# The closing sum of a top-6 expert layer: choices read in halves, three of them added by TensorE in PSUM

## Chip, cores and metric

The kernel runs on one core of one Trainium2 chip. The metric is the device time of one execution in microseconds (us), the median of several. Lines named L... are lines of the kernel before.

## What is computed

One transformer block on 1024 tokens of width 256 (batch 4, sequence 256), float32. Cut to what matters:

```python
x = layernorm(x + attn(x))                      # gated linear recurrence in chunks of 64
# feed-forward part, T = 1024 tokens, E = 64 experts of I = 176, K = 6 choices a token
probs = softmax(x @ gate_w.T); w, idx = top_k(probs, 6); w = w / sum(w)
h = silu(einsum('th,eih->tei', x, experts_w1))
y = einsum('tei,ehi->teh', h, experts_w2)
routed = sum over the token's 6 choices k of  w[t, k] * y[t, idx[t, k]]
shared = (silu(g) * u) @ shared_down.T          # g, u from shared_gate_up
out = layernorm(x + routed + shared)
```

The change concerns two places: how the queue that loads the gathered rows learns how long it has to wait, and the sum over the six choices with the last layer norm.

## The kernel before, in words

All is written engine by engine, in a fixed order; the engines meet at semaphores. SP (SyncE) issues nearly all transfers, POOL (GpSimd) the indirect ones.

**Scatter and gather of the rows.** After each quarter of the tokens has chosen its experts, POOL scatters the tokens' rows (`x1`, width 272) into `rows_dram`, one 128-row slot block for each expert: one indirect transfer for each token tile and choice (`spread`, L387), 48 in all, with a semaphore `scattered[k]` for each choice. A pair of experts is one step j of 32. SP loads its 256 rows with `load_rows(j)` (L285), ahead of which `wait_slots(j)` waits until enough of the scatter has landed: choices 0 and 1 wholly, choices 2 to 5 up to a count that depends on the data. VectorE works out these counts (`count_ends`, `near_n`, L1075), and SP reads them as one word for each choice into a register and takes it apart (`load_need`, L297 and L300). Before, the words of choices 2 and 3 are read at j = 0, ahead of the waits for choices 0 and 1, and those of choices 4 and 5 at j = 2, behind the issue of the first two row loads. TensorE turns the first rows (`turn_x(0)`, L850) behind the last product of the shared experts (`shared_down`, L748), whose sums VectorE takes over in `add_shared` (L1090).

**Expert steps.** For each expert TensorE computes the hidden rows (L865, L872) and the output rows (L879, L885, in PSUM banks 4 to 7), ScalarE weighs them into one of eight buffers (`weigh_y`, L582), and POOL scatters them by an indirect transfer (`put_rows`, L425) into `part_dram`, which holds one row for each token and choice; it signals `put[e % 8]`. `landed` counts the experts whose rows have landed: ScalarE counts the first 56, TensorE the last 8, as the very last thing on its queue, behind `y_copied` of all experts.

**The closing sum.** `base` (128 partitions x 8 token tiles x 256, so 2048 columns; `flat` is its flat view) holds the residual and the shared experts' sum. SP reads the six choices back from `part_dram` into six SBUF buffers `parts[k]` of 1 MB each (L359): choices 0 to 3 each wait for a count of landed experts, choice 4 waits for the puts of experts 55 to 62, choice 5 for that of expert 63. Choice 5 alone is read in two halves of 512 KB, with a semaphore for each. ScalarE copies choice 0 into PSUM banks 0 to 3 (L605), VectorE adds these to `base` (L1221, four instructions of 512 columns), then choices 1 to 4 in one instruction of 2048 columns each (L1226), as they land. The rest goes by four groups g of two token tiles (512 columns): `last_add(g)` adds choice 5 (L1232), takes the moments (L1234, L1236); ScalarE takes the root (L609); `scale(g - 1)` of VectorE (L1242, L1243) follows in its queue behind `last_add(g)`; ScalarE scales each token tile (L614; VectorE the very last one, L1253), and SP stores it (L366). The second half of the tokens is groups 2 and 3.

Of the kernel before, what the change touches and what calls it, by code (L numbers as in the profile page):

```python
# [10 lines left out]
ALU = mybir.AluOpType  # L11
# [9 lines left out]
E, I, K = 64, 176, 6  # L21
# [17 lines left out]
U = 8  # L39
# [17 lines left out]
EARLY = 4  # L57
# [17 lines left out]
def build(nc, x_tok, x_t, w_in, w_out, gate, w1, w2, gu, down, const, out):  # L75
# [4 lines left out]
    with ExitStack() as ctx:  # L80
# [3 lines left out]
        def sem(name):  # L84
            return ctx.enter_context(nc.semaphore(name))

        bank = [ctx.enter_context(nc.psum_tensor(f"bank{i}", [P, 512], F32)) for i in range(8)]
# [50 lines left out]
        TD = TT * D  # L138
        parts = [xtok[:].rearrange("p t d -> p (t d)"), xT[:].rearrange("p b c s -> p (b c s)"),
                 win[:].rearrange("p k c n -> p (k c n)")[:, 0:TD], hsh[:].rearrange("p n t -> p (n t)")[:, 0:TD],  # L140
                 shared_mem[:, 3 * U * D:3 * U * D + TD]]
# [27 lines left out]
        ident = cst[:, C_ID:C_ID + P]  # L169
# [56 lines left out]
        landed = sem("landed")  # L226
        w_ready = [sem(f"w_ready{u}") for u in range(WP)]
        xg_ready = [sem(f"xg_ready{u}") for u in range(UP)]
        put = [sem(f"put{u}") for u in range(U)]
# [14 lines left out]
        over_added = sem("over_added")  # L244
        over_step = sem("over_step")
        sp_turn = sem("sp_turn")
        parts_loaded = [sem(f"parts_loaded{i}") for i in range(7)]
        sum_ready = sem("sum_ready")
        parts_used = sem("parts_used")
        fvar_ready = sem("fvar_ready")  # L250
        fstd_ready = sem("fstd_ready")
# [9 lines left out]
        def _(sp):  # L261
# [33 lines left out]
            def load_need(k):  # L295
                lowest = sum(1 << FIELD * g for g in range(len(NEAR)))
                word = sp.value_load(near_n[8 + k:9 + k, 0:1], min_val=lowest, max_val=lowest * (ALL // ONE))  # L297
                for g in range(len(NEAR)):
                    field = word << FIELD if g == 0 else word >> FIELD * (g - 1)
                    need[k, g] = sp.to_reg(field & (15 * ONE))  # L300

            def wait_slots(j):

                if j == 0:
                    sp.wait_ge(near_known, 1)
                    load_need(2)
                    load_need(3)
                    for k in range(2):
                        sp.wait_ge(scattered[k], ALL)
                if j == 2:  # L310
                    load_need(4)
                    load_need(5)
                if j in NEAR:
                    for k in range(2, min(2 * j + 2, K)):
                        sp.wait_ge(scattered[k], need[k, NEAR.index(j)])
                if j == NEAR_END:
                    for k in range(2, K):
                        sp.wait_ge(scattered[k], ALL)

            for j in range(UP):  # L320
                wait_slots(j)
                load_rows(j)
            for j in range(UP, E // 2):
                sp.wait_ge(xt_ready, j - UP + 1)
                sp.wait_ge(found_ready, (2 * (j - UP) + 1) // G + 1)
                wait_slots(j)
                load_rows(j)
                if WP - 2 <= j + 2 < E // 2:
                    if j + 2 < WP:
                        sp.wait_ge(sh_y_used, TT)  # L330
                    else:
                        sp.wait_ge(ymm_ready, j + 2 - WP + 1)
                    load_weights(j + 2)
# [12 lines left out]
            rows = part_dram.rearrange("(k p t) d -> k p (t d)", k=K, p=P)  # L346
            sp.wait_ge(far_known, 1)
            sp.wait_ge(ymm_ready, E // 2 - WP + 4)
            far_e = [sp.value_load(far_n[k:k + 1, 0:1], min_val=1, max_val=E) for k in range(EARLY)]
            for k in range(K):  # L350
                if k < EARLY:
                    sp.wait_ge(landed, far_e[k])
                else:

                    for e in range(E - K + k - (U - 1 if k == EARLY else 0), E - K + k + 1):
                        sp.wait_ge(put[e % U], 16 * (e // U + 1))
                for h in range(2 if k == K - 1 else 1):
                    n = TD // 2 if k == K - 1 else TD
                    sp.dma_start(parts[k][:, h * n:(h + 1) * n], rows[k][:, h * n:(h + 1) * n]  # L359
                                 ).then_inc(parts_loaded[k + h], 16)  # L360
            for t in range(TT):
                if t < TT - 1:
                    sp.wait_ge(fin_ready, t + 1)
# [261 lines left out]
        def _(pe):  # L625
# [313 lines left out]
            for u in range(U):  # L939
                pe.wait_ge(put[u], 16 * (E // U))  # L940
                pe.sem_inc(landed, 1)

        @block.vector
        def _(dve):
            v = nc.vector
            steps = [0]

            def link(ins):

                steps[0] += 1  # L950
                ins.then_inc(dstep, 1)
                dve.wait_ge(dstep, steps[0])
# [244 lines left out]
            with dve.If(over_n > 0):  # L1197
# [9 lines left out]
                with dve.Fori(0, E // 2) as n:  # L1207
                    for i in range(2):
                        e = bass.ds(n * 2 + i, 1)
# [6 lines left out]
            flat = base[:].rearrange("p t d -> p (t d)")  # L1216

            for q in range(TT // TB):
                dve.wait_ge(sum_ready, q + 1)
                c = slice(q * 512, (q + 1) * 512)  # L1220
                ins = v.tensor_tensor(flat[:, c], flat[:, c], bank[q][:], ALU.add)  # L1221
            link(ins)
            dve.wait_ge(put_issued, 1)
            for k in range(1, K - 1):
                dve.wait_ge(parts_loaded[k], 16)
                v.tensor_tensor(flat, flat, parts[k], ALU.add).then_inc(parts_used, 1)  # L1226
                dve.wait_ge(parts_used, k)

            def last_add(g):
                dve.wait_ge(parts_loaded[K - 1 + g // 2], 16)  # L1230
                c = slice(g * TB * D, (g + 1) * TB * D)
                link(v.tensor_tensor(flat[:, c], flat[:, c], parts[K - 1][:, c], ALU.add))  # L1232
                for i in range(TB):
                    link(v.bn_stats(bst[:, i, :], base[:, g * TB + i, :]))  # L1234
                for i in range(TB):
                    ins = v.bn_aggr(fmv[:, g * TB + i, :], bst[:, i, :])  # L1236
                ins.then_inc(fvar_ready, 1)

            def scale(g):
                r = fstd[:, g * TB:(g + 1) * TB]  # L1240
                dve.wait_ge(fstd_ready, g + 1)
                link(v.reciprocal(r, r))  # L1242
                v.scalar_tensor_tensor(fshift[:, g * TB:(g + 1) * TB], fmv[:, g * TB:(g + 1) * TB, 0], -1.0, r,  # L1243
                                       ALU.mult, ALU.mult).then_inc(scale_ready, 1)

            for g in range(TT // TB):
                last_add(g)
                if g > 0:
                    scale(g - 1)
# [69 lines left out]
```

## Time and profile before

| | us |
|---|---|
| median of 3 runs | 275.8 (273.49 to 277.2) |
| the profiled execution, its own time | 277.19 |
| its span in the profile | 275.4 |
| TensorE busy | 209.1 (76%) |
| VectorE busy | 122.1 (44%) |
| POOL busy | 123.2 (45%) |
| ScalarE busy | 100.1 (36%) |

The span runs from the first to the last recorded instruction; the time of an execution is 1.8 us longer than the span here. PE is TensorE's matmul side and PEld its weight load, DVE is VectorE, ACT is ScalarE; SPq is SP's queue, whose records of transfers are the issues. Starts are counted from the start of the span. The granted clock is a share of TensorE's full 2.4 GHz: 1.00 is that, 0.50 is 1.2 GHz.

### The profile page before, as it was taken

Reading aid. Unit: us, or ns where it says so; the run is one execution under the profiler, and the core shown is the slowest. Engines: PE = TensorE matmul, PEld = TensorE weight load, DVE = VectorE, ACT = ScalarE, POOL = GpSimd, SP = SyncE. Lnnn points to the kernel's source line nnn. Section 1 sums busy time; section 2 is a strip of 40 time slices with the busy share of each in tenths; the row PEclk is TensorE's granted clock in tenths of the full one; section 3 lists DMA queues with packets and bytes.
Section 4 is the critical chain, followed back from the end, with each engine's and each line's share of the span. In section 5 each row is a group of like instructions: output and inputs, shape, how many; then the busy total and the mean of one; then the engine's idle time right before and its main releaser. Section 6 shows DMA issues by size and latency. Waiting matters only on the chain.

```text
span 275.4 us, 4127 instructions
## 1 busy us (share of the span) xinstructions
PE 209.1 (76%) x1365; PEld 167.9 (61%) x1365; DVE 122.1 (44%) x382; ACT 100.1 (36%) x202; POOL 123.2 (45%) x124
## 2 busy tenths in 40 slices
PE   2999998883969797038999999999999989580000
PEld 2876887772847675036788888888888767350000
DVE  1337899949664450014633333333333211106794
ACT  2153787483255401000123333333333332244024
POOL 3051053757757377710143455555555557443000
PEclk9999999997797999658999999999999999886555
DMA  7999999998323227430689999999999653166904
GB/s 253 378 433 428 427 395 377 405 410 314 118 82 127 102 100 250 150 126 4 198 300 384 378 385 369 341 368 385 360 386 383 225 174 116 46 207 224 399 36 152
DMA packets 30216, 73.63 MB, mean 267 GB/s; under 512 B 4600, under 2 KB 15466, under 8 KB 28528
## 3 DMA queue, kind: packets, MB, share of 16 engines
q1 hardware_dynamic: 24240, 57.72, 57.2%
q0 software_dynamic: 5376, 14.56, 14.0%
q10 hardware_dynamic: 576, 1.05, 1.0%
q8 instruction: 13, 0.21, 0.3%
q14 instruction: 11, 0.09, 0.1%
HBM read 46.70 MB, written 28.70 MB: 274 GB/s over the span
## 4 chain that ended last, share of the span: by engine, by line
PE 55%; DVE 16%; another core or an unknown queue 10%; issue 6%; DMA 6%; ACT 4%; POOL 1%; ACTq 0%; DVEq 0%; SPq 0%; POOLq 0%
PE bank L879 10%; PE bank L865 9%; PE bank L631 7%; PE bank L885 7%; PE bank L872 6%; PE bank L850 5%; PE bank L730 5%; DMA shared_mem<-part_rows 3%; PE bank L748 3%; DMA xT<-x_t 2%; DMA part_rows<-shared_mem,rid 1%; DVE bst L1234 1%; ACT shared_mem L582 1%; DVE base L1232 1%
## 5 line engine op out<-in xcount | busy, mean ns | idle before, releaser
L425 POOL DMA_INDIRECT part_rows<-shared_mem,rid x64 | 62.3, 973 | 70.6 <-ACT shared_mem L582 56.5
L387 POOL DMA_INDIRECT slot_rows<-x,slot x48 | 49.1, 1022 | 27.4 <-DVE slot L1059 13.9
L1189 DVE COPY shared_mem<-bank 128x512 f32<-128x512 f32 x32 | 21.9, 687 | 73.8 <-PE bank L850 63.4
L574 ACT ACTIVATE shared_mem<-bank 128x384 f32<-128x384 f32 x32 | 15.5, 490 | 88.9 <-PE bank L872 64.1
L631 PE MATMUL bank<-xT,win 128*128 128x256 f32 x160 | 39.3, 403 | 4.9 <-DMA xT<-x_t 4.9
L631 PEld LDWEIGHTS bank<-xT,win 128*128 128x128 f32 x160 | 31.7, 202 | 10.9 <-DMA xT<-x_t 4.9
L582 ACT ACTIVATE shared_mem<-bank,wts 128x256 f32<-128x256 f32 x64 | 25.4, 475 | 9.7 <-PE bank L885 9.4
L730 PE MATMUL bank<-x1T,guw 128*128 128x256 f32 (+1 forms) x96 | 25.6, 418 | 3.3 <-DVE hsh L1085 2.8
L879 PE MATMUL bank<-w2s,shared_mem 128*128 128x256 f32 x96 | 24.0, 387 | 5.2 <-ACT shared_mem L574 3.0
L865 PE MATMUL bank<-shared_mem,w1s 128*128 128x128 f32 x192 | 24.9, 282 | 1.2 <-DVE shared_mem L1189 1.2
L865 PEld LDWEIGHTS bank<-shared_mem,w1s 128*128 128x128 f32 x192 | 23.4, 197 | 2.1 <-issue 2.0
L748 PE MATMUL bank<-downw,hsh 128*128 128x256 f32 (+1 forms) x48 | 13.8, 444 | 13.2 <-DVE base L1090 13.2
L730 PEld LDWEIGHTS bank<-x1T,guw 128*128 128x128 f32 (+1 forms) x96 | 18.5, 201 | 7.9 <-issue 4.2
L879 PEld LDWEIGHTS bank<-w2s,shared_mem 128*128 128x128 f32 x96 | 17.1, 190 | 8.6 <-issue 4.7
L748 PEld LDWEIGHTS bank<-downw,hsh 128*128 128x128 f32 (+1 forms) x48 | 10.6, 226 | 15.4 <-issue 13.6
L850 PE MATMUL bank<-cst,xg 128*128 128x128 f32 x128 | 18.1, 280 | 0.4 <-DVE shared_mem L1189 0.4
L850 PEld LDWEIGHTS bank<-cst,xg 128*128 128x128 f32 x128 | 13.6, 141 | 6.1 <-issue 6.1
L885 PE MATMUL bank<-w2s,shared_mem 48*128 48x256 f32 x96 | 15.0, 420 | 0.0
L872 PE MATMUL bank<-shared_mem,w1s 128*48 128x128 f32 x192 | 13.9, 282 | 0.0
L872 PEld LDWEIGHTS bank<-shared_mem,w1s 128*48 128x48 f32 x192 | 9.9, 123 | 4.8 <-issue 4.6
L379 POOL TENSOR_TENSOR shared_mem<-shared_mem 128x512 f32<-128x512 f32 x2 | 2.9, 1470 | 21.6 <-ACT shared_mem L487 12.5
L1085 DVE TENSOR_TENSOR hsh<-sg,bank 128x256 f32<-128x256 f32 (+1 forms) x12 | 5.0, 414 | 14.4 <-PE bank L730 8.4
(147 smaller groups left out, 272.7 us busy)
## 6 DMA issues: line engine op xcount, KB each, us to landing
slot_rows<-xg SPq DMA_DIRECT2D x1, 10752.0 KB, 33.6
xg<-slot_rows SPq DMA_DIRECT2D x32, 336.0 KB
w2s<-w SPq DMA_DIRECT2D x24, 384.0 KB
w1s<-w SPq DMA_DIRECT2D x24, 352.0 KB
hsh<-w SPq DMA_DIRECT2D x4, 384.0 KB
hsh<-w SPq DMA_DIRECT2D x4, 352.0 KB
win<-w_in SPq DMA_DIRECT2D x5, 256.0 KB, 7.0
xT<-x_t ACTq DMA_DIRECT2D x4, 256.0 KB, 5.7
```

What stands on the lines that cost most here:

```text
L387: nc.gpsimd.indirect_dma_start(rows_dram, bass.IndirectOffsetOnAxis(ap=slot[:, n:n + 1], axis=0), x1[:, t, :], None, bounds_check=last_slo ...
L425: nc.gpsimd.indirect_dma_start(part_dram, bass.IndirectOffsetOnAxis(ap=rid[:, e:e + 1], axis=0), ysb[:, e % U, :], None, bounds_check=last ...
L582: nc.scalar.activation(ysb[:, e % U, :], bank[4 + e % 4][:, 0:D], ACT.Copy, scale=wts[:, e:e + 1]).then_inc(y_copied, 1)
L631: last = mm(out[:, c2 * S:(c2 + 1) * S], win[:, kind, c, c2 * P:(c2 + 1) * P], xT[:, b, c, :], start=(c == 0), stop=(c == DC - 1))
L730: last = mm(bank[1 + 2 * part + u % 2][0:m, 0:t1 - t0], guw[:, c, col:col + m], x1T[:, c, t0:t1], start=(c == 0), stop=(c == DC - 1))
L748: last = mm(bank[6 + t % 2][:, 0:D], hsh[0:m, n, t * P:(t + 1) * P], downw[0:m, n, :], start=(n == 0), stop=(n == 2))
L850: last = tp(bank[j % 2][:, i * D + c * P:i * D + (c + 1) * P], xg[:, (2 * j + i) % U, c * P:(c + 1) * P], ident)
L865: mm(bank[2 + j % 2][:, i * P:(i + 1) * P], w1r[j % WP][:, w:w + IA], xgT[:, j % UP, i * D + c * P:i * D + (c + 1) * P], start=(c == 0), s ...
L872: last = mm(bank[2 + j % 2][i * ODD:i * ODD + IB, 2 * P:3 * P], w1r[j % WP][:, w + IA:w + I], xgT[:, j % UP, i * D + c * P:i * D + (c + 1) ...
L879: mm(bank[4 + (2 * j + i) % 4][:, 0:D], hT[:, j % UP, i * P:(i + 1) * P], w2r[j % WP][:, i * D:(i + 1) * D], start=True, stop=False)
L885: last = mm(bank[4 + (2 * j + i) % 4][:, 0:D], hT[r, j % UP, 2 * P:3 * P], w2r[j % WP][r, 2 * D:3 * D], start=False, stop=True)
L1189: v.tensor_copy(xgT[:, j % UP, :], bank[j % 2][:, 0:2 * D]).then_inc(xt_copied, 1)
```

## The change

- SP reads all four words of needs (choices 2 to 5) at j = 0; the reading at j = 2 is gone.
- Choices 2, 3, 4 and 5 are each read in two halves of the columns (tokens' groups 0 and 1, then 2 and 3), 512 KB each. SP issues choices 0 and 1 whole and the first halves of 2 to 5, with the waits that the whole ones had, and behind them the second ("late") halves of 2 to 5, with no further wait. Ten transfers in place of seven.
- TensorE, behind its counts of the last landed experts, multiplies the late halves of choices 2, 3 and 4 by the identity into PSUM banks 6 and 7 and lets PSUM accumulate: six matmul statements of 128 x 128 by 128 x 512, float32, choice by choice. The last one of each bank raises `late_ready`.
- VectorE adds choice 1 whole as before, the first halves of choices 2, 3 and 4 by instructions of 1024 columns, then groups 0 and 1 as before; ahead of `last_add` of groups 2 and 3 it waits for `late_ready` and adds the bank to `base` (512 columns).

```diff
                 if j == 0:
                     sp.wait_ge(near_known, 1)
-                    load_need(2)
-                    load_need(3)
+                    for k in range(2, K):
+                        load_need(k)
                     for k in range(2):
                         sp.wait_ge(scattered[k], ALL)
-                if j == 2:
-                    load_need(4)
-                    load_need(5)
...
-            for k in range(K):
-                if k < EARLY:
-                    sp.wait_ge(landed, far_e[k])
-                else:
-
-                    for e in range(E - K + k - (U - 1 if k == EARLY else 0), E - K + k + 1):
-                        sp.wait_ge(put[e % U], 16 * (e // U + 1))
-                for h in range(2 if k == K - 1 else 1):
-                    n = TD // 2 if k == K - 1 else TD
-                    sp.dma_start(parts[k][:, h * n:(h + 1) * n], rows[k][:, h * n:(h + 1) * n]
-                                 ).then_inc(parts_loaded[k + h], 16)
+            for h in range(2):
+                for k in range(2 if h else 0, K):
+                    if h == 0 and k < EARLY:
+                        sp.wait_ge(landed, far_e[k])
+                    elif h == 0:
+
+                        for e in range(E - K + k - (U - 1 if k == EARLY else 0), E - K + k + 1):
+                            sp.wait_ge(put[e % U], 16 * (e // U + 1))
+                    c = slice(0, TD) if k < 2 else slice(h * TD // 2, (h + 1) * TD // 2)
+                    sp.dma_start(parts[k][:, c], rows[k][:, c]).then_inc(parts_late[k] if h else parts_loaded[k], 16)
...
+            for k in range(2, K - 1):
+                pe.wait_ge(parts_late[k], 16)
+                for q in range(2, 4):
+                    last = mm(bank[4 + q][:], ident, parts[k][:, q * 512:(q + 1) * 512], start=(k == 2), stop=(k == K - 2))
+                    if k == K - 2:
+                        last.then_inc(late_ready, 1)
...
-            for k in range(1, K - 1):
-                dve.wait_ge(parts_loaded[k], 16)
-                v.tensor_tensor(flat, flat, parts[k], ALU.add).then_inc(parts_used, 1)
-                dve.wait_ge(parts_used, k)
+            dve.wait_ge(parts_loaded[1], 16)
+            v.tensor_tensor(flat, flat, parts[1], ALU.add).then_inc(parts_used, 1)
+            dve.wait_ge(parts_used, 1)
+
+            def add_half(k, h):
+                dve.wait_ge((parts_loaded, parts_late)[h][k], 16)
+                c = slice(h * TD // 2, (h + 1) * TD // 2)
+                link(v.tensor_tensor(flat[:, c], flat[:, c], parts[k][:, c], ALU.add))
...
+            for k in range(2, K - 1):
+                add_half(k, 0)
             for g in range(TT // TB):
+                if g >= 2:
+                    dve.wait_ge(late_ready, g - 1)
+                    c = slice(g * 512, (g + 1) * 512)
+                    link(v.tensor_tensor(flat[:, c], flat[:, c], bank[4 + g][:], ALU.add))
                 last_add(g)
```

## Rows read from the trace of the kernel before

**Rows 1.** The page: busy time, TensorE's granted clock and DMA in 40 slices
```profile
PE 209.1 (76%) x1365; PEld 167.9 (61%) x1365; DVE 122.1 (44%) x382; ACT 100.1 (36%) x202; POOL 123.2 (45%) x124
...
PEclk9999999997797999658999999999999999886555
DMA  7999999998323227430689999999999653166904
```

**Rows 2.** The chain that ended last, from 244 us: start, length, what
```profile
248.66 3.58 DMA part_rows<-shared_mem,rid
...
252.32 8.38 DMA shared_mem<-part_rows
...
260.80 2.30 DVE base L1226
...
263.13 0.70 DVE base L1232
...
272.27 0.49 ACT base L614
```

**Rows 3.** Timeline from 225 us: issues of the reads, TensorE's last matmul, VectorE's adds
```profile
245.91 0.70 PE L885 MATMUL bank<-w2s,shared_mem 48*128 48x256 f32 x4
...
249.75 0.32 SPq L359 DMA_DIRECT2D win<-part_rows  x1
250.11 1.46 SPq L359 DMA_DIRECT2D hsh<-part_rows  x1
...
251.12 2.29 DVE L1226 TENSOR_TENSOR base<-base,xT 128x2048 f32<-128x2048 f32 x1 [0.62 <-DVE base L1221]
...
254.90 0.80 SPq L359 DMA_DIRECT2D x<-part_rows  x2
...
264.94 0.66 DVE L1232 TENSOR_TENSOR base<-base,x 128x512 f32<-128x512 f32 x1
...
266.96 0.68 DVE L1232 TENSOR_TENSOR base<-base,x 128x512 f32<-128x512 f32 x1
...
269.01 0.69 DVE L1232 TENSOR_TENSOR base<-base,x 128x512 f32<-128x512 f32 x1
```

**Rows 4.** DMA issues: KB each, median us from issue to landing
```profile
win<-part_rows SPq DMA_DIRECT2D x1, 1024.0 KB, 4.9
hsh<-part_rows SPq DMA_DIRECT2D x1, 1024.0 KB, 8.1
...
x<-part_rows SPq DMA_DIRECT2D x2, 512.0 KB, 7.5
out<-base SPq DMA_DIRECT2D x8, 128.0 KB, 1.7
```

**Rows 5.** Stretches of the reading: busy by engine, PEclk, DMA share, GB/s
```profile
251.00:253.00 2.00, 0.00 (x0) 0.00 (x0) 1.88 (x1) 0.00 (x0) 0.03 (x1) 0.50 0.85 297
...
255.60:258.20 2.60, 0.00 (x0) 0.00 (x0) 1.45 (x1) 0.00 (x0) 0.00 (x0) 0.50 1.01 388
258.20:260.70 2.50, 0.00 (x0) 0.00 (x0) 2.29 (x1) 0.00 (x0) 0.00 (x0) 0.50 0.99 411
```

**Rows 6.** L748 and L1221 by line: count, ns min/median/max, first and last start
```profile
L748 PE MATMUL bank<-downw,hsh x48: 377/379/766, 89.2 to 126.1; 128*128 128x256 f32 x32, 96*128 96x256 f32 x16
...
L1221 DVE TENSOR_TENSOR base<-base,bank x4: 677/678/686, 248.0 to 249.8; 128x512 f32<-128x512 f32 x4
```

**Rows 7.** L748 in two stretches: PE busy, PEld busy, PEclk, DMA share, GB/s
```profile
105.10:108.20 3.10, 2.76 (x12) 2.28 (x12) 1.00 0.81 202
121.20:126.70 5.50, 5.34 (x12) 3.87 (x12) 0.53 0.00 0
```

**Rows 8.** All engines around TensorE's restarts, columns as in rows 5
```profile
66.90:71.80 4.90, 4.84 (x18) 4.32 (x19) 4.48 (x8) 0.87 (x2) 3.99 (x4) 0.50 0.39 147
71.80:74.00 2.20, 2.20 (x12) 1.78 (x11) 0.56 (x2) 1.41 (x2) 1.59 (x3) 1.00 0.21 78
...
121.30:126.30 5.00, 4.99 (x12) 4.00 (x13) 0.62 (x2) 0.00 (x0) 0.00 (x0) 0.50 0.00 0
126.30:127.00 0.70, 0.70 (x13) 0.51 (x11) 0.31 (x1) 0.00 (x0) 0.00 (x0) 0.93 0.00 0
...
252.00:275.30 23.30, 0.00 (x0) 0.00 (x0) 16.52 (x33) 4.80 (x11) 0.00 (x0) 0.50 0.57 219
```

**Rows 9.** Row loads, words and TensorE's wait for VectorE, 96 to 130 us
```profile
103.71 0.37 SPq L285 DMA_DIRECT2D xg<-slot_rows  x1
106.08 10.40 SPq L285 DMA_DIRECT2D xg<-slot_rows  x3
...
L297 SPq TENSOR_LOAD <-near_n x4: 16/398/709, 98.9 to 109.4; - x4
...
121.31 5.34 PE L748 MATMUL bank<-downw,hsh 128*128 128x256 f32 x12 [13.18 <-DVE base L1090]
...
126.72 0.64 PE L850 MATMUL bank<-cst,xg 128*128 128x128 f32 x4
```

More of the change, by code:

```diff
@@ L246, in build @@
         sp_turn = sem("sp_turn")
-        parts_loaded = [sem(f"parts_loaded{i}") for i in range(7)]
+        parts_loaded = [sem(f"parts_loaded{k}") for k in range(K)]
+        parts_late = [sem(f"parts_late{k}") for k in range(K)]
         sum_ready = sem("sum_ready")
+        late_ready = sem("late_ready")
         parts_used = sem("parts_used")
@@ L1223, in _ @@
             dve.wait_ge(put_issued, 1)
-            for k in range(1, K - 1):
-                dve.wait_ge(parts_loaded[k], 16)
-                v.tensor_tensor(flat, flat, parts[k], ALU.add).then_inc(parts_used, 1)
-                dve.wait_ge(parts_used, k)
+            dve.wait_ge(parts_loaded[1], 16)
[5 more added lines that the diff above has]
+                link(v.tensor_tensor(flat[:, c], flat[:, c], parts[k][:, c], ALU.add))
             def last_add(g):
-                dve.wait_ge(parts_loaded[K - 1 + g // 2], 16)
+                dve.wait_ge((parts_loaded, parts_late)[g // 2][K - 1], 16)
                 c = slice(g * TB * D, (g + 1) * TB * D)
```

## The prediction

> **What bounds the kernel now.** I read the page first [rows 1]: TensorE is busy 76% of the span, VectorE 44%, but in the last three slices TensorE does nothing and its granted clock is at half, while DMA is nearly full and then idle. The change is in that tail, so the averages say little. The chain of waits [rows 2] gives its order: the last indirect put of the chain lands at 252.2, the read of choice 4 lands 8.4 us after its issue at 252.32, VectorE adds it, and from 263.13 to the end only VectorE's groups, a ScalarE scale and a store are left. The timeline [rows 3] shows the two resources side by side. VectorE adds choice 1 from 251.12 to 253.4 and then is nearly never idle; the reads are issued from 249.75 to 255.7, and keep the queues full until about 263 [rows 4, 5]. So reads and adds are nearly in balance up to 263.1, after which VectorE alone decides: its groups start at 263.13, 264.94, 266.96 and 269.01 [rows 2, 3], so a group costs 1.8 to 2.05 us. TensorE's last matmul is over at 246.6 [rows 3]; it is free, but cold.
>
> The other place is around 100 us [rows 9]: TensorE waits 13.2 us for VectorE up to 121.3, and first uses a gathered row at 126.7.
>
> **The words of needs.** SP reads four words between 98.9 and 109.4 whichever way; the change only puts the last two ahead of the first row load, issued at 103.71 before. Their price there has no row of its own. From below it is nothing or a small gain (the third row load no longer waits for them). From above, the three row loads from the second on span 10.4 us with these two words among them, so the words cost at most some 9 us. The first load is then issued by 113 and, a few us later, has landed by 116; its user TensorE comes at 126.7, so some 10 us of cover are left. Queued behind on SP are only row loads, and the scatter on POOL doesn't wait for them. I take 0. Were TensorE's wait of 13.2 us not there, its first use would be near 113.5 and the words would cost up to 2.5 us.
>
> **Which reads land when.** Choice 2's first half is issued at 249.75 as before. A whole choice took 4.9 us there; at 297 to 411 GB/s [rows 5] half of it is 1.3 to 1.8 us less, so it lands near 253. Choice 3's first half is issued by 251.6 and choice 4's at 252.32; each is 0.5 MB, so they land near 254.4 and 255.7. Choice 5's first half must still wait for the last put and is issued at 254.90, with little ahead of it. A store of 128 KB takes 1.7 us [rows 4], of which 0.3 is data, so 1.4 is fixed; with 1.3 for 512 KB it lands near 257.7. The late halves go out 0.4 us apart (0.80 for two issues, rows 3) behind it, and lie in the queues one behind the other: 0.52 MB at 400 GB/s, 1.27 us each. So late choice 2 lands at 259.0, 3 at 260.2, 4 at 261.5, 5 at 262.8. SP issues ten transfers in place of seven, 1.2 us more, all before it has a store to issue. The stores of groups 0 and 1 now start near 262 and meet only the end of the reads.
>
> That queued reads do not each pay the 1.4 us is seen from the stretches: the DMA share is 1.01 and 0.99 across the ends of two transfers [rows 5]. The Trainium skill (DMA: Bandwidth & Descriptors, Anatomy of one DMA) gives every transfer a fixed cost of about 2 us, mostly its completion, and would warn against cutting six reads into ten. It is a rival below if it were serial; the trace puts it beside the next transfer's data.
>
> **VectorE, first half.** Choice 1 ends at 253.4. An add of 2048 columns takes 2.29 us and one of 512 takes 0.68 [rows 3, 6], so one of 1024 is 1.22. Three of them, with 0.03 between, run from 253.45 to 257.2, their reads just ahead of them. Group 0 starts at 257.75 when choice 5's first half has landed, against 263.13 before; group 1 at 259.55; both are done at 261.6. This is the gain so far: 5.4 us of VectorE's time, 3.2 of it adds given to TensorE, the rest the order of the reads. It counts only if groups 2 and 3 can follow.
>
> **TensorE.** It is queued behind nothing but its last landing counts, and starts when late choice 2 lands, 259.05. One statement is two records (48 records for 24 statements at L748, rows 6). Twelve records of 256 columns take 2.76 us at the full clock and 5.34 at half [rows 7], so 0.23 and 0.445 each. Columns double, records per statement stay two: 0.92 or 1.78 us a statement. The trace has no statement of 512 columns in float32; from below it could be nothing beyond the landing of choice 4 (bank 6 ready 0.9 after 261.5), from above 1.78 throughout. Which clock? It is 0.50 for all of 252 to 275 with TensorE idle [rows 8], so it starts at half. In two restarts of before, from 66.9 and from 121.3, with TensorE busy nearly all the time, the clock came back after 4.9 and 5.0 us [rows 8]. Its data are there (choice 3 at 260.2, the first pair ends at 262.6), so it will be busy all the time here too, and I take 5.0: 2.8 statements at 1.78 by 264.05, the other 3.2 at 0.92. The fifth statement, bank 6, ends at 266.0, the sixth, bank 7, at 266.95.
>
> **VectorE, second half.** It idles from 261.6 to 266.1. Behind its wait stand last_add(2) and also scale(1), for which ScalarE and the stores of tiles 2 and 3 wait; these are early compared with the end. Then: bank 6 added 0.70 (0.68 at L1221, rows 6), last_add(2) and scale(1) 2.05, bank 7 added 0.70, so last_add(3) starts at 269.55. Before it was 269.01. What follows is the same in number and kind, so the tail is +0.5 us. The adds that were removed from VectorE come back as its wait for a cold TensorE. The break-even is bank 6 ready at 265.5, which with these durations is a clock that comes back 3.9 us after the start.
>
> **Sum.** 277.19 of the profiled execution, + 0 for the words, + 0.5 for the tail: 277.7. The median shown is 1.4 below that execution, so the forecast is 275.8 + 0.5 = 276.3.
>
> **Rivals.**
> A. The forecast, the clock coming back in the middle: 276.3, with its own range 275 to 277.5. Chance 0.45.
> B. Slower: TensorE stays at half clock for all six statements, because pauses between the choices' landings keep it from being busy enough. Bank 6 is ready at 259.05 + 5 x 1.78 = 267.95, last_add(3) starts at 271.45: +2.4, 278.2. For it: the clock is low at the start, and the work is short. Against: two restarts that recovered in 5 us. It decides from the moment that bank 6 comes later than 265.5. Chance 0.2.
> C. Faster: TensorE is quicker than I sum, by an earlier clock or by cheaper wide matmuls. At 0.92 throughout, bank 6 is ready at 263.65 and the tail is -1.9; at the landing bound it is -3.1. So near 273.3. Against: no restart in the trace had the full clock that soon after a long idle time. Chance 0.15.
> D. Slower: each read pays its 1.4 us serially, so halves land 2.7 us apart: late choice 5 at 268.5, which last_add(2) needs; last_add(3) starts at 271.25, +2.2, 278.0. Against: the DMA share above. Chance 0.04.
> E. The words change the stretch around 110 us: if SP's early reading lets row loads go together and half of TensorE's 13.2 us of waiting goes, 270. Nothing in the rows links them, since TensorE waits for VectorE there. Chance 0.07.
> F. The early words delay the first rows past their cover, up to 2.5 us and with B some 281. Chance 0.04.
> G. The edit does what it says but nothing moves, since the stores or ScalarE turn out to set the end: 275.8. Chance 0.05; against it, the chain has them for the last us only.
>
> **Numbers.** Two per cent of 275.8 is 5.5 us, about what a measurement of this kernel can tell from no change; only E reaches it on one side and F on the other. Faster 0.07, within 0.88, slower 0.05. The range takes in B, C and half the spread of the runs shown (273.49 to 277.2): 272.6 to 279.0.
>
> **What would show it.** Right: group 0 starts near 257.8; six statements of TensorE, twelve records, from 259, the first near 0.9 us a record and the last near 0.45, with the clock rising near 264; VectorE idle some 4.5 us ahead of the bank 6 add, released by TensorE; the words cause no new wait of TensorE for rows. Wrong: a wait of VectorE that ends with a transfer in place of a matmul, late halves landing more than 1.5 us apart, the clock rising before 262.9 or never, or TensorE's wait ahead of 121 us changed by more than 2 us.

## The result, and the profile after

| | before | changed |
|---|---|---|
| median of 26 executions each, us | 276.39 | 278.72 (275.02 to 283.7) |
| the profiled execution, us | 277.19 | 278.98 |
| its span, us | 275.4 | 277.2 |
| start of TensorE's last expert record (L885), us | 246.23 | 244.67 |
| from there to the end of the span, us | 29.2 | 32.5 |

The ratio to before is 1.0065, with a 95% interval of 1.0032 to 1.0097: a loss of some 1.8 us. It leaves out the executions more than 1.5% above the fastest of their kernel, which the medians hold, and so is smaller than theirs. The last row of the table says more than the spans. Up to the last expert matmul only the reading of the words differs, and that part happened to be 1.6 us shorter in this execution; the tail is 3.3 us longer. From here on, "in the tail" means counted from the start of that last expert record, so that executions can be laid over each other.

The page, TensorE's busy time and granted clock in 40 slices, against [rows 1]:

```profile
PE   2999998874969794067999999999999986930360
...
PEclk9999999998989999559999999999999999785586
```

TensorE works once more near the end, and its clock comes back only there. The chain from 244 us, against [rows 2]:

```profile
248.38 5.71 DMA part_rows<-shared_mem,rid
...
254.47 6.13 DMA win<-part_rows
...
260.64 6.62 PE bank L946 x10
...
267.29 0.70 DVE base L1263
```

Before, choice 4's read and VectorE's adds stood here. Now it is the late half of choice 2 (`win`), then TensorE's six statements (L946), then VectorE. The timeline, against [rows 3] (L1238 adds a half, L1263 a bank, L1243 choice 5):

```profile
253.66 1.22 DVE L1238 TENSOR_TENSOR base<-base,win 128x1024 f32<-128x1024 f32 x1 [1.82 <-DMA win<-part_rows]
254.11 0.32 SPq L359 DMA_DIRECT2D x<-part_rows  x1
254.47 0.43 SPq L359 DMA_DIRECT2D win<-part_rows  x1
...
258.61 0.69 DVE L1243 TENSOR_TENSOR base<-base,x 128x512 f32<-128x512 f32 x1 [0.97 <-DMA x<-part_rows]
...
260.64 3.78 PE L946 MATMUL bank<-win,cst 128*128 128x512 f32 x4 [15.60 <-DMA win<-part_rows]
...
266.23 1.88 PE L946 MATMUL bank<-shared_mem,cst 128*128 128x512 f32 x4
...
267.29 0.69 DVE L1263 TENSOR_TENSOR base<-base,bank 128x512 f32<-128x512 f32 x1 [4.76 <-PE bank L946]
...
270.78 0.69 DVE L1243 TENSOR_TENSOR base<-base,x 128x512 f32<-128x512 f32 x1
```

Group 0 starts at 258.61, which is 13.9 us in the tail against 16.9 before: VectorE did gain time, 3.0 us where the forecast had 5.4. It then waits 4.76 us for TensorE, and the last group's add starts 26.1 us in the tail, against 22.8 before [rows 3]. The first four records take 3.78 us, the last four 1.88. Stretches of the same trace, columns as in [rows 5]:

```profile
248.70:254.10 5.40, 0.00 (x0) 0.00 (x0) 2.96 (x3) 0.58 (x1) 0.77 (x2) 0.50 0.82 232
254.10:258.50 4.40, 0.00 (x0) 0.00 (x0) 3.24 (x3) 0.00 (x0) 0.00 (x0) 0.50 0.95 323
...
260.60:264.80 4.20, 4.16 (x5) 1.85 (x6) 1.79 (x7) 1.58 (x4) 0.00 (x0) 0.50 0.77 304
264.80:267.30 2.50, 2.50 (x7) 1.14 (x6) 0.01 (x1) 0.00 (x0) 0.00 (x0) 1.00 0.06 21
```

The clock is at 1.2 GHz for the first 4.2 us of TensorE's work and at 2.4 GHz after. The reads are slower than before: 232 GB/s from the issue of choice 2's first half to the last put's landing, and 323 in the next 4.4 us. The kernel before in about the same two stretches:

```profile
250.20:254.90 4.70, 0.00 (x0) 0.00 (x0) 2.73 (x3) 0.64 (x1) 0.83 (x2) 0.50 0.92 311
254.90:260.20 5.30, 0.00 (x0) 0.00 (x0) 4.04 (x2) 0.00 (x0) 0.00 (x0) 0.50 0.99 393
```

The first of them begins 0.45 us behind the issue of choice 2's read; from the issue on it is 287 GB/s.

Around 110 us, against [rows 9]:

```profile
110.84 21.26 SPq L287 DMA_DIRECT2D xg<-slot_rows  x7
...
119.92 5.26 PE L747 MATMUL bank<-downw,hsh 128*128 128x256 f32 x12 [13.17 <-DVE base L1097]
...
125.25 0.63 PE L849 MATMUL bank<-cst,xg 128*128 128x128 f32 x4
```

The first row load goes out at 110.84 in place of 103.71, and TensorE's wait is the same to 0.01 us: the delay lay under it.

### The profile page after: what moved, and what is told of

It is laid out like the page before. It is cut to its first block, busy times and chain, and to the rows that moved or that the text cites. A ratio compares the mean times of both kernels' runs of the same rounds, so it can differ in the third digit from the quotient of the medians.

```text
span 277.2 us, 4158 instructions
## 1 busy us (share of the span) xinstructions
PE 214.9 (78%) x1377; PEld 169.7 (61%) x1377; DVE 120.4 (43%) x384; ACT 100.2 (36%) x202; POOL 123.1 (44%) x124
## 3 DMA queue, kind: packets, MB, share of 16 engines
q0 software_dynamic: 5376, 14.56, 13.9%
## 4 chain that ended last, share of the span: by engine, by line
PE 56%; DVE 15%; another core or an unknown queue 10%; issue 6%; DMA 6%; ACT 4%; POOL 1%; ACTq 0%; SPq 0%; DVEq 0%; POOLq 0%
PE bank L878 10%; PE bank L864 9%; PE bank L884 7%; PE bank L630 7%; PE bank L871 6%; PE bank L849 5%; PE bank L729 5%; PE bank L747 3%; PE bank L946 2%; DMA win<-part_rows 2%; DMA part_rows<-shared_mem,rid 2%; DMA xT<-x_t 2%; ACT shared_mem L581 1%; DVE shared_mem L987 1%
## 5 line engine op out<-in xcount | busy, mean ns | idle before, releaser
L386 POOL DMA_INDIRECT slot_rows<-x,slot x48 | 49.0, 1020 | 26.8 <-issue 13.4
L630 PE MATMUL bank<-xT,win 128*128 128x256 f32 x160 | 38.5, 397 | 5.1 <-DMA xT<-x_t 5.1
L630 PEld LDWEIGHTS bank<-xT,win 128*128 128x128 f32 x160 | 31.1, 198 | 10.8 <-DMA xT<-x_t 5.1
L864 PEld LDWEIGHTS bank<-shared_mem,w1s 128*128 128x128 f32 x192 | 23.4, 197 | 2.1 <-issue 2.1
L747 PE MATMUL bank<-downw,hsh 128*128 128x256 f32 (+1 forms) x48 | 13.8, 442 | 13.2 <-DVE base L1097 13.2
L747 PEld LDWEIGHTS bank<-downw,hsh 128*128 128x128 f32 (+1 forms) x48 | 10.6, 226 | 15.4 <-issue 13.5
L849 PEld LDWEIGHTS bank<-cst,xg 128*128 128x128 f32 x128 | 13.6, 141 | 6.1 <-issue 6.1
L946 PE MATMUL bank<-win,cst 128*128 128x512 f32 x4 | 3.8, 1101 | 15.6 <-DMA win<-part_rows 15.6
L871 PE MATMUL bank<-shared_mem,w1s 128*48 128x128 f32 x192 | 13.9, 282 | 0.0
L1092 DVE TENSOR_TENSOR hsh<-sg,bank 128x256 f32<-128x256 f32 (+1 forms) x12 | 5.0, 414 | 18.7 <-remote 14.9
```

The lines of the kernel that those rows point to most:

```text
L386: nc.gpsimd.indirect_dma_start(rows_dram, bass.IndirectOffsetOnAxis(ap=slot[:, n:n + 1], axis=0), x1[:, t, :], None, bounds_check=last_slo ...
L630: last = mm(out[:, c2 * S:(c2 + 1) * S], win[:, kind, c, c2 * P:(c2 + 1) * P], xT[:, b, c, :], start=(c == 0), stop=(c == DC - 1))
L747: last = mm(bank[6 + t % 2][:, 0:D], hsh[0:m, n, t * P:(t + 1) * P], downw[0:m, n, :], start=(n == 0), stop=(n == 2))
L849: last = tp(bank[j % 2][:, i * D + c * P:i * D + (c + 1) * P], xg[:, (2 * j + i) % U, c * P:(c + 1) * P], ident)
L864: mm(bank[2 + j % 2][:, i * P:(i + 1) * P], w1r[j % WP][:, w:w + IA], xgT[:, j % UP, i * D + c * P:i * D + (c + 1) * P], start=(c == 0), s ...
L871: last = mm(bank[2 + j % 2][i * ODD:i * ODD + IB, 2 * P:3 * P], w1r[j % WP][:, w + IA:w + I], xgT[:, j % UP, i * D + c * P:i * D + (c + 1) ...
```

## The experiments

Each has its ratio to the kernel before with the 95% interval, from executions on one chip. The tail is from one profiled execution each. Landings are those of the read's last part in the trace. The last four columns are us in the tail.

| kernel | ratio | choice 5's first half: issued, landed | last read landed | last add | end of span |
|---|---|---|---|---|---|
| before | | 8.7, 15.8 | 17.0 | 22.8 | 29.2 |
| changed | 1.0065 | 9.4, 13.9 | 19.8 | 26.1 | 32.5 |
| e6, changed again | 1.0129 (1.0072 to 1.0187) | 10.1, 13.7 | 20.1 | 26.1 | 32.5 |
| e1, words alone | 0.9997 (0.9952 to 1.0042) | 9.3, 15.9 | 17.1 | 22.9 | 29.3 |
| e2, VectorE adds late halves | 0.9971 (0.9914 to 1.0028) | 7.7, 13.9 | 19.0 | 23.6 | 30.0 |
| e3, TensorE kept busy | 1.0087 (1.0043 to 1.0131) | 8.1, 13.4 | 19.1 | 23.9 | 30.3 |
| e4, two choices on TensorE | 1.0034 (0.9986 to 1.0082) | 8.7, 13.1 | 19.2 | 23.8 | 30.2 |
| e5, adjacent halves | 1.0066 (1.0007 to 1.0125) | 9.3, 17.6 | 18.8 | 24.6 | 31.0 |
| e7, late halves in the gap | 1.0058 (0.9998 to 1.0117) | 7.6, 17.1 | 19.6 | 24.4 | 30.7 |
| e8, contiguous halves | 0.9964 (0.9906 to 1.0022) | 8.1, 13.6 | 18.7 | 23.4 | 29.7 |
| e9, 2 and 3 whole, on TensorE | 0.9935 (0.9899 to 0.9971) | 8.7, 14.3 | 17.0 | 21.7 | 28.1 |
| e12, 2 and 3 whole, on VectorE | 0.9968 (0.9928 to 1.0009) | 7.9, 15.6 | 18.2 | 23.0 | 29.4 |
| e10, quarters | one execution, 278.83 us | 10.8, 17.9 | 19.1 | 24.9 | 31.3 |
| e11, by partitions | one execution, 284.31 us | 9.4, 22.4 | 23.6 | 29.7 | 36.1 |

e5 to e8 ran on a slower chip, on which the kernel before had a median of 281.69 us; ratios compare within a chip. The front, up to the last expert record, took 242.7 to 247.6 us in the profiled executions of the other chips, though the kernels differ there in the words at most. That spread is larger than most effects here, and it is why the tail is read beside the ratio. How far one profile can be trusted for the tail is seen from the changed kernel and e6: 32.5 us twice, although the fronts were 244.7 and 252.3. The tail is still not the time: e9 and e12 have the same reads, and their last one landed 1.2 us apart; and the change of the tail and that of the ratio part by up to 1.7 us, either way (e2: tail 0.9 us longer than before, time 0.8 us shorter; e3: tail 1.1 us longer, time 2.4 us). What the front adds to that was not found.

**e1: the words alone.**

```diff
-                    load_need(2)
-                    load_need(3)
+                    for k in range(2, K):
+                        load_need(k)
...
-                if j == 2:
-                    load_need(4)
-                    load_need(5)
```

> The kernel before with only the four words of needs read at j = 0. Theory 1 (words are hidden, the tail carries the whole loss): ratio to before within 0.3% of 1, TensorE's wait ahead of the last four shared products stays at 13.2 us, and its first use of a row stays at about 5.5 us behind that wait's end; the first row load is issued some 7 us later than the 103.71 of before. Rival (words carry the loss): the time rises by 1.5 to 2.5 us, about 0.6 to 0.9%, and TensorE waits for rows or its 13.2 us grow.

No effect: 0.9997, the first row load at 110.3 us, TensorE's wait 13.19 us. The words are not the cause, though the interval would hide 1.2 to 1.3 us either way.

**e6: the changed kernel again.**

> The changed kernel once more, on the chip of the others of this call: a ratio of 1.006 to 1.009 and the same tail (32.5 us from the start of the last expert matmul to the end of the span, within 0.7). It shows how far one profile speaks for the kernel.

The tail repeats. The ratio on this other chip, 1.0129, is above what was expected, though its interval meets that of the first comparison. The sign is safe; the two ratios put the size at 0.65 and 1.3%.

**e2: VectorE adds the late halves**, TensorE has no part.

```diff
-            for k in range(2, K - 1):
-                pe.wait_ge(parts_late[k], 16)
...
+                if g == 2:
+                    for k in range(2, K - 1):
+                        add_half(k, 1)
```

> The changed kernel without TensorE's share: the late halves of choices 2, 3 and 4 are added by VectorE, 1024 columns each, between groups 1 and 2. Theory 1 (the cold TensorE is what VectorE waits for): VectorE ends group 1 as in the changed kernel, spends 3 x 1.25 = 3.75 us on the adds in place of 4.8 us of waiting and 2 x 0.7 of bank adds, so the start of the last add, counted from TensorE's last expert matmul, comes 2.5 us earlier than in the changed kernel and some 0.7 us earlier than before; ratio to before 0.995 to 1.000. Rival (the reads in halves are what costs, TensorE's matmuls only sit in their shadow): VectorE waits for the late half of choice 4 or 5 and the ratio stays at 1.005 or more.

Last add 2.5 us earlier than in the changed kernel, as expected, and the time followed: 0.9971, whose interval ends just below the start of the changed kernel's. But the last add is 0.8 us later than before and not 0.7 earlier; e8, with the same adds, has it at 23.4. The timeline shows where the rest is.

```profile
253.37 1.22 DVE L1231 TENSOR_TENSOR base<-base,win 128x1024 f32<-128x1024 f32 x1 [0.38 <-DMA win<-part_rows]
...
256.25 1.23 DVE L1231 TENSOR_TENSOR base<-base,hsh 128x1024 f32<-128x1024 f32 x1 [1.66 <-DMA hsh<-part_rows]
...
258.52 1.23 DVE L1231 TENSOR_TENSOR base<-base,shared_mem 128x1024 f32<-128x1024 f32 x1 [1.05 <-DMA shared_mem<-part_rows]
```

VectorE waits 3.1 us for three first halves that the forecast had just ahead of it. TensorE's wait is one part of the loss; the reads are the other.

**e3: TensorE kept busy** between its last expert and the first late half, by 49 bf16 products of 512 columns into bank 4, whose result is not used.

```diff
+            def keep_clock(n):
+                for i in range(n):
+                    mm(bank[4][:], ones[:], mask[:].rearrange("p t e -> p (t e)"), start=True, stop=True)
...
+                if u >= 4:
+                    keep_clock((8, 1, 8, 8)[u - 4])
                 pe.wait_ge(put[u], 16 * (E // U))
                 pe.sem_inc(landed, 1)
+            keep_clock(24)
```

> The changed kernel with TensorE kept busy between its last expert and the first late half by 49 bf16 products of 512 columns into bank 4, spread between its waits for the last puts. Their result is not used. Theory 1 (the clock is what the six statements cost): granted clock 1.00 at their start, 0.92 us a statement, bank 6 ready 4.6 us after the first late half lands in place of 6.6, so 2.0 us less than the changed kernel, ratio to before 0.998 to 1.001. Rival (what is late are the reads, and the clock would have been hidden by choice 4's landing): bank 6 comes within 0.5 us of where it was. A second rival: the added products delay the counts of landed experts, and with them the reads of choices 2 and 3, by up to 1 us.

```profile
254.68 9.03 PE L940 MATMUL bank<-mask,ones 128*128 128x512 bf16 x39
...
263.55 1.88 PE L953 MATMUL bank<-win,cst 128*128 128x512 f32 x4
...
268.04 0.69 DVE L1270 TENSOR_TENSOR base<-base,bank 128x512 f32<-128x512 f32 x1 [2.96 <-PE bank L953]
```

Theory 1 held in the tail. The first four records take 1.88 us in place of 3.78, bank 6 is ready 4.5 us after TensorE's first statement in place of 6.6, and the tail is 2.2 us shorter. The added products ran 0.8 us too long: choice 2's late half had landed at 262.71. The second rival fell too: choice 2 was issued 3.5 us in the tail, as before. The expected ratio of 0.998 to 1.001 was missed, at 1.0087. In this profile the front took 247.6 us, 3.0 more than in the changed kernel's, so its tail's gain does not show in its time; nor does it in the ratio of all twelve executions. What the clock costs is thus shown in the tail and not in the time. Whether the front is longer by chance or through the added code is open.

**e4: two choices on TensorE**, choice 4's late half on VectorE behind group 1.

```diff
-            for k in range(2, K - 1):
+            for k in range(2, K - 2):
                 pe.wait_ge(parts_late[k], 16)
...
+                if g == 2:
+                    add_half(K - 2, 1)
```

> The changed kernel with only choices 2 and 3 given to TensorE (four statements); the late half of choice 4 is added by VectorE in its idle time behind group 1. Theory 1: bank 6 is ready with the third statement, some 4.5 us after the first late half lands (3 x 1.78 less the recovery of the clock) in place of 6.6, so 2.1 us earlier; VectorE's 1.25 us for choice 4 lies in its wait. Ratio to before 0.998 to 1.001. Rival (late halves bound): VectorE waits for the late half of choice 4 or 5 for as long as it had waited for the bank, and nothing is gained.

The tail is 2.3 us shorter than the changed kernel's, as expected. VectorE waits 0.8 us for choice 4's late half and then 1.2 for bank 6: here TensorE's clock came back 5.2 us after its start and not 4.2. The tail is still 1.0 us longer than before, and the ratio, 1.0034, lies above the expected 0.998 to 1.001 and is clear neither of before nor of the changed kernel. Neither a warm nor a shorter TensorE brings the tail back to before: the first late half, with which its work starts, landed at 15.1 (e3) and 14.8 us (e4) in the tail, where the forecast had 12.8.

**e5, e8, e10, e11: what slows the reads.** All on the kernel before except e8, which is e2 with the rows of each half laid out as one contiguous piece in DRAM.

For e5 (e10 has 4 in place of the new 2 for choices 2 to 4; VectorE waits for all the pieces of a choice):

```diff
-                for h in range(2 if k == K - 1 else 1):
-                    n = TD // 2 if k == K - 1 else TD
+                for h in range(2 if k >= 2 else 1):
+                    n = TD // 2 if k >= 2 else TD
```

For e8, with the row numbers of the scatter to match:

```diff
-            rows = part_dram.rearrange("(k p t) d -> k p (t d)", k=K, p=P)
+            rows = part_dram.rearrange("(k h p t) d -> k p h (t d)", k=K, p=P, h=2)
```

For e11, choices 2 to 4 in two reads each:

```diff
-                    sp.dma_start(parts[k][:, h * n:(h + 1) * n], rows[k][:, h * n:(h + 1) * n]
...
+                for h in range(2 if k >= 2 else 1):
+                    if k == K - 1:
+                        r, c = slice(0, P), slice(h * TD // 2, (h + 1) * TD // 2)
+                    else:
+                        r, c = slice(h * P // 2, (h + 1) * P // 2) if k >= 2 else slice(0, P), slice(0, TD)
+                    sp.dma_start(parts[k][r, c], rows[k][r, c]
```

> The kernel before with choices 2, 3 and 4 read in two halves issued directly behind each other, both waited for, and added whole as before. Theory P (a read in pieces of 4 KB costs throughput by itself): the last half of choice 5 lands about 2 us later than before (19.1 in place of 17.0 us behind the start of the last expert matmul), choice 4 lands 1.5 to 2 us later, ratio 1.005 to 1.008. Theory Q (it is the order, first halves of all choices and then second halves, that costs): choice 5 lands within 0.4 us of before, ratio within 0.3% of 1.

> As the kernel in which VectorE adds the late halves, but the rows of a choice lie in DRAM so that each half is one contiguous piece of 512 KB (the row numbers that the scatter uses are changed to match). Theory S (the slow stretches come from reading 4 KB of every 8 KB): the first halves land 1.3 us apart and the last late half 17.0 to 17.5 us behind the start of the last expert matmul in place of 19; ratio 0.990 to 0.995. Rival (they come from something else that runs then): the landings stay within 0.5 us, ratio 0.995 to 1.000.

> The kernel before with choices 2, 3 and 4 each read in four adjacent quarters of the columns (2 KB a partition), all waited for, added whole. If smaller pieces are what slows the reads, the last half of choice 5 lands later than with halves (18.8 us behind the start of the last expert matmul): 20.5 to 22.5. If it were a fixed share for splitting at all, it stays near 18.8.

> The kernel before with choices 2, 3 and 4 each read in two reads of 64 partitions, so that there are as many reads as with halves but the pieces stay 8 KB. If the size of the pieces counts, the last half of choice 5 lands where it did before, 17.0 to 17.4 us behind the start of the last expert matmul. If the number of reads counts, it lands near 18.8.

In e5 nothing but the cutting differs, and theory P held: the last read lands 1.8 us later (18.8 against 17.0; 17.1 in e1), the last add 1.8 later, ratio 1.0066. Its profile is from the slower chip, where the kernel before has none, but all the profiles agree. Counted from the issue of choice 2's first read to the last landing, the four kernels that read choices 2 and 3 whole (before, e1, e9, e12) took 13.4 to 13.8 us, and the nine that cut them into halves or quarters 14.9 to 16.5. So cutting these two costs, whatever the order. It is not the pattern of 4 KB in every 8 KB: contiguous halves land last at 18.7 against 19.0 in e2 (e8's rival held). It does not grow with smaller pieces: quarters land last at 19.1, where 20.5 to 22.5 was expected. Reads of 64 partitions answered another question: they are much slower than either theory had it, so e11 says nothing on the number of reads. In e5 the time is lost early: choice 2 was complete 10.6 us in the tail against 8.4 before, which is already more than the 1.8 us at the end. The stretch from the issue of choice 2's read to the last put's landing in e5, columns as in [rows 5]:

```profile
253.30:259.10 5.80, 0.00 (x0) 0.00 (x0) 3.07 (x3) 1.12 (x1) 1.09 (x2) 0.62 0.83 238
```

The same stretch in e8:

```profile
254.20:258.50 4.30, 0.00 (x0) 0.00 (x0) 2.95 (x3) 0.85 (x1) 1.04 (x2) 0.50 0.79 207
```

And in e9 (below), which reads choices 2 and 3 whole:

```profile
249.30:254.50 5.20, 0.00 (x0) 0.00 (x0) 3.31 (x4) 1.09 (x1) 1.09 (x2) 0.50 0.89 292
```

Cut reads move 207 to 238 GB/s in these and in the changed kernel, whole ones 292. It is not a clean division: by the same measure e6, cut, moved 267 and e12, with choices 2 and 3 whole, 243, in stretches of 6.4 and 3.5 us. Nor does it belong to the puts alone: in the 5.3 us after the last one e5 moved 342, where before had 393. Why cut reads are slower was not found. The Trainium skill (DMA: Bandwidth & Descriptors, Rules for kernel authors) asks for 128 partitions and at least 1 MiB per DMA for full bandwidth. On the partitions e11 agrees, with 220 and 245 GB/s (last section). On the size this case is divided: e5 loses its 1.8 us, but the queued late halves of the changed kernel, 512 KB each, landed 1.3 us apart, by an estimate some 400 GB/s.

**e7: late halves of choices 2 and 3 issued while SP would wait for the last put.**

```diff
+            for k, h in ((0, 0), (1, 0), (2, 0), (3, 0), (4, 0), (2, 1), (3, 1), (5, 0), (4, 1), (5, 1)):
```

> As the kernel in which VectorE adds the late halves, but SP issues the late halves of choices 2 and 3 ahead of its wait for the last put, and VectorE adds them ahead of group 0; only choice 4's late half is added between groups 1 and 2. Theory 1 (VectorE's work behind choice 5's first half is what is left, and the queues have room while SP waits): the first half of choice 5 lands within 1 us of where it did (13.9 us behind the start of the last expert matmul), group 0 starts there, and the last add starts 2 to 2.5 us earlier than 23.6, so the ratio is 0.988 to 0.994. Rival (the reads bound): choice 5's first half lands 2.5 us later behind the two that were put ahead of it, and the ratio stays at 0.996 or more.

The rival held: choice 5's first half landed at 17.1, behind the two put ahead of it, and the ratio was 1.0058. The queues had no room.

**e9 and e12: choices 2 and 3 whole, 4 and 5 in halves.** In e9 TensorE adds the second halves of 2, 3 and 4, starting with choice 2 when the whole read is there; in e12, the kernel before with these reads, VectorE does all the adding. For e9:

```diff
-                for k in range(2 if h else 0, K):
+                for k in range(4 if h else 0, K):
...
-                pe.wait_ge(parts_late[k], 16)
+                pe.wait_ge(parts_late[k] if k == 4 else parts_loaded[k], 16)
```

> The changed kernel with choices 2 and 3 read whole (8 KB a partition) and only 4 and 5 in halves; TensorE adds the second halves of 2, 3 and 4 as before, starting with choice 2 when its whole read has landed. Theory P (pieces of 4 KB ahead of the last put slow the reads, and TensorE's cold start lies under VectorE's work if it may start 7 us earlier): TensorE starts about 8.7 us behind the start of the last expert matmul in place of 16, its clock is back before choice 4's second half lands near 16, bank 6 is ready near 17, VectorE does not wait for TensorE, and the last add starts at 21.5 to 22.3 in place of 22.8 before and 26.1 in the changed kernel; ratio 0.994 to 0.999. Rival (reads in the new order stay late): VectorE waits for choice 4's or 5's half, last add at 23 or later, ratio 1.000 or more.

> The kernel before (no TensorE in the sum) with the reads of the last one: choices 2 and 3 whole, 4 and 5 in halves; VectorE adds choice 4's halves ahead of group 0 and ahead of group 2. Theory P: all reads have landed by 17.6 us behind the start of the last expert matmul, the last add starts at 22.3 to 22.8, so ratio 0.997 to 1.001. Rival: halves of choice 4 and 5 land 1.5 us later as in the other kernels with halves, last add at 24, ratio 1.004.

The timeline of e9:

```profile
254.50 0.32 SPq L359 DMA_DIRECT2D x<-part_rows  x1
...
254.62 3.75 PE L946 MATMUL bank<-win,cst 128*128 128x512 f32 x4 [8.46 <-DMA part_rows<-shared_mem,rid]
...
261.54 1.98 PE L946 MATMUL bank<-shared_mem,cst 128*128 128x512 f32 x4 [0.99 <-DMA shared_mem<-part_rows]
...
264.03 0.68 DVE L1263 TENSOR_TENSOR base<-base,bank 128x512 f32<-128x512 f32 x1
...
267.52 0.69 DVE L1243 TENSOR_TENSOR base<-base,x 128x512 f32<-128x512 f32 x1
```

TensorE starts as cold as ever (3.75 us for four records), but 8.8 us in the tail and not 16.0. Its clock comes back 4.5 us after that, and it is done before VectorE asks: the bank add at 264.03 has no wait. The last read lands at 17.0, the last add starts at 21.7, 1.1 us earlier than before, and the ratio is 0.9935, with an interval below 1 and just under the expected 0.994 to 0.999: theory P held, and the gain on the kernel before is 0.65%.

e12, without TensorE, has 0.9968, its interval reaching past 1 and over most of e9's, so what TensorE adds is not shown in the time. In the tail its last add starts 1.3 us later than e9's, but choice 2's read also went out 0.9 us later there, and its last read landed at 18.2 where 17.6 was expected. An estimate takes this out: from e12's add of choice 3 to its last add are 10.74 us without a wait, and choice 3 landed at 11.75 in e9, so with e9's landings the last add would start near 22.6. Against e9's 21.7 that leaves some 0.9 us for TensorE once its start is early.

## Why the prediction was right or wrong

The direction and one half of the mechanism held: a small loss, because VectorE's saved adds come back as a wait for a cold TensorE. The other half, reads that are slower when cut, was not in the forecast, and so the size was too small. The tail grew by 3.3 us where 0.5 was forecast, and the median came at 278.72, where 276.3 was forecast. That is inside the range of 272.6 to 279.0 by luck: the range was as wide as that for rivals B and C and the spread, none of which is what happened, and rival A's own 275 to 277.5 was left.

- The words at nothing: held. e1 gives 0.9997, the first row load went out 7.1 us later (up to 9 was the bound), TensorE's wait stayed at 13.2.
- Which reads land when: this step failed. Choice 5's first half was to land 11.5 us in the tail and landed at 13.9; the late half of choice 2 at 12.8, and it was 15.9. Most of it was there before choice 5's turn: the first halves of choices 2, 3 and 4 were to land at 6.8, 8.2 and 9.5 and landed at 8.9, 10.4 and 11.7. Two terms were wrong. A half was to take 1.3 to 1.8 us less than the 4.9 of a whole choice; choice 2's took 4.86, and in the eight kernels with halves it took 3.9 to 6.2, against 4.9 to 5.4 for a whole one. I took the rate of whole reads for cut ones, and e5 shows the cutting alone to cost 1.8 us at the last read. And choice 5's half was to have "little ahead of it", but choice 4's landed 2.2 us after its issue. The rest is the step from choice 5's half to the next, 2.1 us in place of 1.27. The last put's landing, 0.8 us later than before, does not explain it: in the six kernels with the same first halves (changed, e6, e2, e3, e4, e8) choice 5's was issued between 7.7 and 10.1 and landed between 13.1 and 13.9, at 13.9 for the earliest issue and 13.7 for the latest.
- That queued reads don't pay their fixed cost one by one: held. The late halves of choices 2 to 5 landed 1.3 us apart, so rival D was not what happened.
- VectorE, first half: an add of 1024 columns takes 1.22, as summed. The three were to run without waiting; in the changed kernel two of them waited, 1.8 and 0.3 us.
- TensorE: 6.6 us from start to bank 6, forecast 6.95; the clock came back after 4.2 us, forecast 5.0 (3.8 in e6, 4.5 in e9, 5.2 in e4). e3 shows the clock's part by itself, 2.2 us of the tail. Rivals B and C, the clock low throughout or cheap statements, did not occur.
- VectorE's wait for bank 6: 4.76 us, forecast 4.5. It agrees by luck, because both of its ends came late, by 2.5 and 2.8 us.
- Sum of the tail: 3.1 for the start of TensorE, less 0.35 for its work, makes 2.8 beside the 0.5 forecast, and that is the 3.3 measured.

The forecast's break-even was a bank 6 ready at 265.5, that is 19.3 us in the tail; it was ready at 22.6. What the forecast did not ask is whether TensorE could start before the late halves: e9 does, and gains.

## What to carry to other kernels

Work handed to an engine that has been idle must start early enough to lie under something; the price is its clock and the landing of its data, not its own length. When a read is cut so that its first part comes early, price the parts from cut reads, not from the rate of whole ones. Where runs of identical code differ by more than the effect, lay the profiles over each other from the last common event, and keep the ratio beside them, for the two need not agree.

## What was not expected of the hardware

Reads of 64 partitions, 8 KB each, moved 220 and 245 GB/s with the DMA share at 1.01 and 1.00, where reads of 128 partitions had 388 to 411 at the same share [rows 5]. In e11:

```profile
255.00:260.00 5.00, 0.00 (x0) 0.00 (x0) 1.67 (x1) 0.00 (x0) 0.00 (x0) 0.50 1.01 220
260.00:268.00 8.00, 0.00 (x0) 0.00 (x0) 3.00 (x3) 0.00 (x0) 0.00 (x0) 0.50 1.00 245
```

So a full DMA share does not mean full bandwidth. And cutting three 1 MB reads in two costs 1.8 us in all; in the one execution with them cut in four it was hardly more (last read landed at 19.1 against 18.8).
